# Two of the four closing layer norms take their sums and squares on ScalarE in place of VectorE

### Which function is being tuned?

```python
def _layernorm(x, axis=-1, eps=1e-05):
    m = jnp.mean(x, axis=axis, keepdims=True)
    v = jnp.var(x, axis=axis, keepdims=True)
    return (x - m) / jnp.sqrt(v + eps)

x = _layernorm(x + _L0_ffn_ref(x, ...), axis=-1)   # routed_out + shared_out in _L0_ffn_ref
```

### What was edited?

For chunks 0 and 1 VectorE no longer takes the moments. ScalarE makes a copy of each tile with an accumulated sum, a small activation that turns the four sums into negated means, a square of each tile with the negated mean as bias and an accumulated sum, and a small activation that turns these into variances. Then GpSimd and the norm go on as before. Chunks 2 and 3 keep their moments on VectorE. The copies and squares are written to four tiles of a scratch that nothing reads.

```diff
+BY_ACT = 2
...
+    junk = [arena[:, t * D:(t + 1) * D] for t in range(CH)]
+    total_of = [stats[:, 92 + 4 * q:96 + 4 * q] for q in range(BY_ACT)]
+    square_of = [stats[:, 104 + 4 * q:108 + 4 * q] for q in range(BY_ACT)]
...
+            def summed(q):
+
+                mv, _, _, neg, _ = norm_o if q % 2 else norm_h
+                act.wait_ge(both_in, q + 1)
+                for t in range(CH):
+                    last = nc.scalar.activation(junk[t], x1[:, q * CH + t, :], ACT.Copy, accum_out=total_of[q][:, t:t + 1])
+                last.then_inc(sum_made, 1)
+                act.wait_ge(sum_made, q + 1)
+                nc.scalar.activation(neg, total_of[q], ACT.Copy, scale=-1.0 / D).then_inc(mean_made, 1)
+                act.wait_ge(mean_made, q + 1)
+                for t in range(CH):
+                    last = nc.scalar.activation(junk[t], x1[:, q * CH + t, :], ACT.Square, bias=neg[:, t:t + 1],
+                                                accum_out=square_of[q][:, t:t + 1])
+                last.then_inc(square_made, 1)
+                act.wait_ge(square_made, q + 1)
+                nc.scalar.activation(mv[:, :, 1:2], square_of[q].unsqueeze(2), ACT.Copy, scale=1.0 / D).then_inc(var_made, 1)
+
             for q in range(CHUNKS):
+                if q < BY_ACT:
+                    summed(q)
                 act.wait_ge(t_bias, q + 1)
...
-                wait(dve, t_normed, q - 1)
-                moments(lambda t: x1[:, q * CH + t, :], norm_o if q % 2 else norm_h, t_stats, t_mv, t_neg, q + 1)
+                if q >= BY_ACT:
+                    wait(dve, t_normed, q - 1)
+                    moments(lambda t: x1[:, q * CH + t, :], norm_o if q % 2 else norm_h, t_stats, t_mv, t_neg, q + 1 - BY_ACT)
...
-                pool.wait_ge(neg_sem, n)
+                if neg_sem is t_neg:
+                    pool.wait_ge(t_neg, n - BY_ACT)
+                elif neg_sem is not None:
+                    pool.wait_ge(neg_sem, n)
...
-                rsqrt(norm_o if q % 2 else norm_h, ln_eps, t_neg, t_var, t_rstd, t_bias, q + 1)
+                if q < BY_ACT:
+                    pool.wait_ge(var_made, q + 1)
+                rsqrt(norm_o if q % 2 else norm_h, ln_eps, None if q < BY_ACT else t_neg, t_var, t_rstd, t_bias, q + 1)
```

More of the change, by code:

```diff
@@ L1277, in feed_forward @@
             sem("t_" + n) for n in ("first_in", "both_in", "stats", "mv", "neg", "var", "rstd", "bias", "normed", "stored")]
+        sum_made, mean_made, square_made, var_made = [sem("t_" + n) for n in ("sum", "mean", "square", "variance")]
         block = ctx.enter_context(nc.Block())
```

### Where does the old version spend its time?

One profiled execution on the slowest core, in us unless ns is written; L12 is line 12 of the kernel. 1 busy time (PEld: TensorE's weight loads), 2 busy tenths in 40 slices (PEclk: granted clock), 3 DMA queues, 4 the chain that ended last, 5 costly groups with the idle time before them and its releaser, 6 DMA issues. The chain is left out here.

```text
span 929.4 us, 17695 instructions
## 1 busy us (share of the span) xinstructions
PE 843.8 (91%) x5581; PEld 704.4 (76%) x5588; DVE 686.2 (74%) x1582; ACT 459.6 (49%) x1007; POOL 598.3 (64%) x777
## 2 busy tenths in 40 slices
PE   0969999999999999999999999997879988899980
PEld 0748888888888888888888888886766767799970
DVE  4768798888887888988888878885464667555556
ACT  0434555545554545555455545454344655266643
POOL 3057877877878878778778788784071277244432
PEclk9989999999999999999999999999999899999996
DMA  8760022022021020220220211602620012244454
GB/s 299 280 189 7 13 52 63 0 62 57 6 62 47 16 62 6 56 62 0 62 57 6 62 42 20 133 17 93 169 87 1 24 52 71 83 116 126 121 175 137
DMA packets 56940, 69.60 MB, mean 75 GB/s; under 512 B 5686, under 2 KB 51430, under 8 KB 56006
## 3 DMA queue, kind: packets, MB, share of 16 engines
q1 hardware_dynamic: 50342, 58.36, 22.3%
q0 software_dynamic: 3472, 9.35, 2.7%
q10 hardware_dynamic: 3088, 1.40, 0.5%
HBM read 37.61 MB, written 31.50 MB: 74 GB/s over the span
## 5 line engine op out<-in xcount | busy, mean ns | idle before, releaser
L616 PE MATMUL psum<-w_split,x_parts 128*128 128x512 f32 x1152 | 298.9, 405 | 3.7 <-PEq L197 3.7
L616 PEld LDWEIGHTS psum<-w_split,x_parts 128*128 128x128 f32 x1152 | 210.8, 191 | 43.0 <-issue 4.3
L868 POOL TENSOR_TENSOR arena<-arena,rot_s 128x256 f32<-128x256 f32 x128 | 157.6, 1250 | 71.3 <-issue 37.8
L744 ACT ACTIVATE arena<-arena 128x1024 f32<-128x1024 f32 x64 | 68.0, 1062 | 126.9 <-DVE arena L828 126.9
L879 POOL TENSOR_TENSOR stats<-stats 128x8 f32<-128x8 f32 x64 | 123.1, 1923 | 5.0
L883 POOL TENSOR_TENSOR arena<-arena,stats 128x1024 f32<-128x1024 f32 x64 | 122.2, 1910 | 5.0
L644 PE MATMUL psum<-wo,arena 128*128 128x256 f32 x512 | 121.3, 380 | 1.4 <-ACT arena L739 1.4
L724 ACT ACTIVATE arena<-psum 64x128 f32<-64x128 f32 x256 | 69.5, 271 | 68.5 <-PE psum L661 66.1
L644 PEld LDWEIGHTS psum<-wo,arena 128*128 128x128 f32 x512 | 92.3, 190 | 11.7 <-ACT arena L739 1.8
L833 DVE TENSOR_TENSOR arena<-arena,rot_c 128x1024 f32<-128x1024 f32 x64 | 78.4, 1225 | 8.4
L771 DVE TENSOR_REDUCE stats<-arena 128x8 f32<-128x1024 f32 x64 | 77.6, 1213 | 0.0
(11 more groups left out here) (268 smaller groups left out, 1652.0 us busy)
## 6 DMA issues: line engine op xcount, KB each, us to landing
routed_rows<-wds_raw SPq DMA_DIRECT2D x17, 1032.0 KB, 7.3
arena<-routed_rows SPq DMA_DIRECT2D x39, 129.0 KB, 2.4
arena<-y_rows SPq DMA_DIRECT2D x8, 512.0 KB, 4.6
x<-in_x SPq DMA_DIRECT2D x1, 2048.0 KB, 11.3
wo<-in_Wo SPq DMA_DIRECT2D x1, 2048.0 KB, 20.0
arena<-in_Wq SPq DMA_DIRECT2D x1, 2048.0 KB, 24.3
arena<-in_Wlk SPq DMA_DIRECT2D x1, 2048.0 KB, 19.2
arena<-in_Wlv SPq DMA_DIRECT2D x1, 2048.0 KB, 8.9
```

What stands on the lines that cost most here:

```text
L616: last = nc.tensor.matmul(bank[:, :], xs[:, k, :], w_split[:, i, part, k, g * GW:(g + 1) * GW], start=n == 0, stop=n == 5)
L744: nc.scalar.activation(squares, qk_b, ACT.Square).then_inc(squared, 1)
L868: last = nc.gpsimd.tensor_tensor(halves(part[:, i]), halves(src[:, i, :, 0:ROT])[:, :, ::-1, :], mem["rot_s"][:, i, :].rearrange("p (a b) ...
```

### What were the times without the change?

| | |
|---|---|
| median of 3 runs | 929.26 us (928.27 to 929.78) |
| the profiled execution's own time | 931.32 us |
| its span in the profile | 929.4 us |
| busy over the span: TensorE, VectorE, ScalarE, GpSimd | 91%, 74%, 49%, 64% |
| granted TensorE clock, mean | 0.973 of full |
| last indirect store of expert rows lands | 895.2 us |
| norms of chunks 0, 1, 2, 3 by ScalarE (start) | 905.8, 914.9, 918.4, 923.3 us |
| last activation ends | 925.4 us |

### What was predicted before the run?

It took ScalarE's serial chain, with VectorE waiting for norms through shared buffers, to bound the tail: 929.26 + 3.5 (later end) + 1.6 (accumulator reads) = 934.3 us, 8 times in 10 between 930.8 and 938.3.

### Faster or slower?

The kernel needs nearly the same time, 0.33% more.

Over 22 runs of each kernel the changed kernel took 934.37 us (929.35 to 937.47) and the kernel before 929.74 us (925.7 to 935.06). The ratio is 1.0033, 95% interval [1.0018, 1.0048]: slower by 1.7 to 4.5 us. The medians lie 4.6 us apart, but the means of the same runs (933.46 and 930.38 us) only 3.1 us, as the ratio does. The profiled execution after took 931.73 us with a span of 929.9 us, against 929.4 us before. The spans alone hide the change, since the executions differ by some microseconds ahead of the tail. So the tail is read on its own, from the issue of the first fetch of `y_rows` to the end of the last activation: 895.30 to 925.42, 30.12 us before; 893.70 to 925.90, 32.20 us after.

The account below looks back on a forecast made before the run.

Parts of the forecast that it names:

- If VectorE alone set the end, 4.2 us would be gained: In the last 35 us, taking two moments of 2.09 us off VectorE gains 4.2 us if it alone sets the end.
- The way to a gain that the forecast named: In the tail, cheaper accumulating passes and GpSimd at 1.7 us: chunk 1 normed near 918, 926.5 us; faster by over 0.2%: 0.06.
- the forecast's own 2.1, 1.7 and 2.1 us: After chunk 1's norm: VectorE's moments 2.1, GpSimd 1.7 and norm 2.1 us for chunk 3, ending at 928.9.
- The start of ScalarE's chain: ScalarE's last copy for the shared expert ends 2.0 us earlier, near 903.6, and the serial chain starts there.
- The passes: ScalarE's sums, negated means, squares and variances take about 4.7 us per chunk; 16 accumulator reads add 1.6 us in all.
- GpSimd beside VectorE's adds: GpSimd's three small steps before each of the two new norms meet adds for a part and take 2.9 us.
- The third and fourth chunks' adds hide in the wait: VectorE's adds for chunks 2 and 3 fit within its wait for the norms and add no time.
- The sum: Whole tail: 3.5 us later end plus 1.6 us of accumulator reads on 929.26 us gives 934.3 us.
- A table load for the square: On ScalarE, a possible table load for the square would add to the loss; no size given.

### Why the direction was right and the tail's growth was forecast about twice too large

The change moves the means and variances of the first two of four closing norms from VectorE to ScalarE, and the kernel became 0.33% slower, interval 0.18% to 0.48%. The forecast was 934.3 us from 929.26 us, 0.54% slower, all of it in the tail, the stretch from the issue of the first fetch of the experts' results to the end of the last activation.

**The main cause, shown.** In the last 30 us the work that ends last was VectorE's, in one stretch. After the change it is a serial chain on ScalarE, made twice: sums, means, squares and variance (4.2 us), GpSimd's root and bias (3.2 and 2.2 us), norm (2.1 us). VectorE waits for it: 3.38 us for chunk 0's norm, since chunk 2's moments (the work for its mean and variance) use the same small buffers; 1.75 us for chunk 3's fetch, which SyncE issues behind that norm; 0.92 us for chunk 1's norm. That is 6.05 us of new waits against 4.2 us of work taken off it (1.9 us of the 2.1 us by which the first pair of traces differs). The tail grew from 30.12 and 30.25 us (two traces) to 32.20 and 32.58 us. With chunks 0 and 1 given buffers of their own and the fetch issued early, so that VectorE waits for none of this, the tail was 29.70 us and the time 0.9994 of before [0.9973, 1.0015], with all of ScalarE's added work in place. With one more sum pass of 1.6 us per chunk put into the chain, the tail was 35.26 us.

**"If VectorE alone set the end, 4.2 us would be gained": half of it held.** VectorE's work does fall by that. With chunks 0 and 1 on buffers of their own and the fetch issued early, its last mean came 3.9 us earlier, but the end only 0.4 to 0.6 us earlier, for ScalarE then makes three norms in a row. So the waits are what turns a near tie into a loss; without them ScalarE is the next bound. The way to a gain that the forecast named (cheaper passes, an undisturbed GpSimd, chunk 1 normed near 918 us and 926.5 us in all) needed that norm done 22.7 us after the first fetch's issue (918 - 895.3); it was done after 26.3 us (919.97 - 893.70). And its price was too high: by the forecast's own 2.1, 1.7 and 2.1 us behind that norm the end would come near 923.9 instead of 925.4 us, 1.5 us gained and not 2.8.

**The start of ScalarE's chain: right.** Its last copy for the shared expert was forecast 8.3 us after the first fetch's issue (903.6 - 895.3) and ended 8.3 us after it (902.03 - 893.70).

**The passes: the step that failed.** Each pass was priced by the norm's four activations, 2.07 us, with 16 accumulator reads at 0.1 us on top: 5.5 us for one chunk's mean and variance. Measured were 4.2 us. The sum pass took 1.60 us and the square pass 2.09 us, reads included. These are ScalarE's groups by shape after (line, operation, shapes, count, busy us, mean ns):

```profile
L1599 ACT ACTIVATE x<-x,stats 128x256 f32<-128x256 f32 x16 | 8.3, 590 | 7.2 <-POOL stats L2036 7.2
L1752 ACT ACTIVATE arena<-x,stats 128x256 f32<-128x256 f32 x8 | 4.0, 497 | 0.1
L1746 ACT ACTIVATE arena<-x 128x256 f32<-128x256 f32 x8 | 3.2, 401 | 0.0
L1752 ACT ACTIVATION_READ_ACCUMULATOR arena<-x,stats 128x1 f32 x8 | 1.5, 187 | 0.0
```

The norm takes its scale and its bias from memory, 590 ns; the square only its bias, 497 ns; the copy neither, 401 ns. The Trainium skill has just this on the page ScalarE: Activation LUTs, What ACT_TABLE_LOAD costs: 186 ns and 0.833 ns a column with immediate operands, and about 93 ns for each operand that is a pointer. By that page 256 columns are estimated at 399, 492 and 585 ns, and the trace agrees. The reads were sized rightly, about 0.1 us each. Norm activations overlap by 0.10 us (590 ns long, four in 2.07 us), while the next copy begins just where the last one ended (902.74 + 0.40, 903.14), with the read of 0.19 us across the joint: what a read costs is this lost overlap. Two chunks at 1.3 us less are 2.6 us of the overestimate.

**GpSimd beside VectorE's adds: roughly right.** Forecast 2.9 us for each chunk, measured 3.2 us (906.22 to 909.43) and 2.2 us (915.68 to 917.89), 0.4 us less in all. The root of 128x4 took 1.9 to 2.0 us where it began beside one of the adds and 1.0 us where it didn't, after as before the change. GpSimd's timeline after (chunk 3's adds run from 916.57 to 919.14):

```profile
907.10 2.02 POOL L2034 TENSOR_TENSOR stats<-stats 128x4 f32<-128x4 f32 x1
...
916.03 1.01 POOL L2034 TENSOR_TENSOR stats<-stats 128x4 f32<-128x4 f32 x1
917.12 0.73 POOL L2036 TENSOR_TENSOR stats<-stats 128x4 f32<-128x4 f32 x1
...
918.08 1.92 POOL L2034 TENSOR_TENSOR stats<-stats 128x4 f32<-128x4 f32 x1
```

The Trainium skill (GPSIMD Engine Reference, 1. Specifications) says that GpSimd shares its SBUF interfaces with VectorE and meets contention when VectorE's instruction has two SBUF inputs. The trace agrees: the adds read `x1` and the fetched rows, both in SBUF, and the root slows beside them. Beside VectorE's addition of the shared expert's sum, which reads one of its inputs from PSUM, it did not; before the change:

```profile
915.80 1.23 DVE L1883 TENSOR_TENSOR x<-psum,x 128x1024 f32<-128x1024 f32 x1
916.25 1.01 POOL L2005 TENSOR_TENSOR stats<-stats 128x4 f32<-128x4 f32 x1
```

The times also show how long a step is held up: the multiply of 0.20 us that began at 917.12, beside the add that ended at 917.80 (916.57 + 1.23), ended at 917.85, and in the second trace of the change the same step ended at 923.57, 0.05 us behind an add that ended at 923.52. So a small step caught there ends with the add.

**"The third and fourth chunks' adds hide in the wait": nearly.** The fetch of chunk 3 was issued 4.3 us later in the tail than before (18.3 us after the first fetch's issue, not 14.0) and made VectorE wait 1.75 us, but the wait for chunk 1's norm behind it ended 0.92 us later still. So the fetch did not set the end. Issued early, it gave nothing back (tail 32.85 us). But the adds aren't free: GpSimd's last step for chunk 1 took 0.73 us beside the first of chunk 3's (1.09 us in the second trace), not 0.20, and this step lies in the chain.

**The sum.** The tail was forecast 5.1 us longer (3.5 and 1.6) and grew by 2.2 us: 2.6 us of the difference are the passes, 0.4 us GpSimd. That the first session's median of 934.37 us falls on the forecast of 934.3 us is luck in part: the medians lie 4.6 us apart, the means of the same runs 3.1 us; single runs of either kernel spread over 8 to 9 us, the ratio puts the loss at 1.7 to 4.5 us, and a second session put it at 1.0012 [0.9988, 1.0035]. A loss of 2.2 us fits both. That nothing outside the tail changed was not shown more closely than these intervals allow: up to 1 us elsewhere fits both, and 2.3 us the first.

**A table load for the square,** named as a risk: there was none in this stretch.

### What carries over to other kernels?

When work moves to an engine with idle time, price the whole new path to the next release of its buffers, not the relief of the engine that it leaves: here 4.2 us less on VectorE came with 6.05 us of waits, for two shared sets of small norm buffers and for a fetch queued behind a norm. Before such a move, look for what will now wait for the slower path (shared small buffers, loads issued behind a store's wait) and take those waits away with it; here both together undid the loss (tail 29.70 us, against 30.12 and 30.25 before and 32.20 and 32.58 with the move alone). And price an activation by the row with the same kinds of operands: here scale and bias from memory cost about 0.1 us each.

### What was not expected of the hardware?

An activation with an accumulated output appears as two instructions, and its read of 187 ns costs only about 0.1 us of ScalarE's time, as it overlaps both neighbours; the sum pass of four tiles of 128x256 took 1.60 us in all. The moment at which identical work reaches the tail differs by up to 9.5 us (889.5 to 899.0 us over eight profiles), so a difference of 2 us is seen in the trace of a stretch long before medians of ten runs show it. The granted TensorE clock goes with it: from 600 to 700 and from 700 to 800 us it was 0.91 and 0.92 of full in the trace that came last, 0.93 and 0.98 in the one that came first. And of the 22 runs of the change the two slowest (937.47 us) had a mean granted clock of 0.963, the four below 931 us one of 0.970 to 0.972.
